# Order lists of all engines drawn up anew, and GpSimd's power in two instructions, in a two-layer macaron kernel

**Profiler page.** One profiled execution on the slowest core, in us unless ns is written; L12 is line 12 of the kernel. 1 busy time (PEld: TensorE's weight loads), 2 busy tenths in 40 slices (PEclk: granted clock), 3 DMA queues, 4 the chain that ended last, 5 costly groups with the idle time before them and its releaser, 6 DMA issues. The chain is left out here.

```text
span 1474.0 us, 27223 instructions
## 1 busy us (share of the span) xinstructions
PE 1260.9 (86%) x10352; PEld 733.0 (50%) x10352; DVE 950.3 (64%) x2923; ACT 724.7 (49%) x1245; POOL 420.0 (28%) x707
## 2 busy tenths in 40 slices
PE   5598778988788887998789987888888988889998
PEld 3254454446544465444554445544555434653456
DVE  6986487446983479634896448863488645874267
ACT  3166436644366444664346543565434654456543
POOL 1023102640026400263003630035300362016730
PEclk9799899999999999999999999899998999999999
DMA  3100001000010000100101000010010100011000
GB/s 118 43 2 1 8 22 44 1 8 16 8 52 1 8 22 9 44 1 8 29 2 45 1 8 23 4 48 1 8 30 1 44 2 1 1 51 44 2 1 15
DMA packets 37203, 28.78 MB, mean 20 GB/s; under 512 B 7960, under 2 KB 36304, under 8 KB 37072
## 3 DMA queue, kind: packets, MB, share of 16 engines
q1 hardware_dynamic: 37072, 27.04, 6.8%
HBM read 5.90 MB, written 2.10 MB: 5 GB/s over the span
## 5 line engine op out<-in xcount | busy, mean ns | idle before, releaser
L998 DVE TENSOR_REDUCE left<-bank 128x4 f32<-128x512 f32 x280 | 184.5, 682 | 28.5 <-PE bank L1262 26.7
L849 ACT ACTIVATE right<-bank 128x512 f32<-128x512 f32 x280 | 158.4, 596 | 89.0 <-PE bank L1372 80.3
L805 ACT ACTIVATE left<-bank 128x512 f32<-128x512 f32 x280 | 160.1, 598 | 82.8 <-PE bank L1283 81.3
L719 POOL TENSOR_SCALAR_AFFINE_SELECT left<-left 128x512 f32<-128x512 f32 (+1 forms) x144 | 82.8, 591 | 338.8 <-ACT left L805 303.3
L1196 PE MATMUL bank<-right,pairs 128*128 128x512 f16 x588 | 161.9, 398 | 11.9 <-DVE right L1077 5.8
L739 POOL TENSOR_SCALAR right<-right 128x1024 f32<-128x1024 f32 x168 | 153.0, 911 | 14.7
L1260 PE MATMUL bank<-left 128*128 128x512 f16 (+1 forms) x448 | 120.8, 319 | 34.5 <-DVE left L998 19.6
L719 POOL TENSOR_SCALAR_AFFINE_SELECT right<-right 128x256 f32<-128x256 f32 (+1 forms) x240 | 99.6, 427 | 161.0 <-ACT right L849 150.9
L1098 DVE SCALAR_TENSOR_TENSOR right<-bank,right 128x128 f32<-128x128 f32 x448 | 125.8, 342 | 11.8 <-PE bank L1348 6.9
L1398 PE MATMUL bank<-right 128*32 128x256 f32 (+3 forms) x1792 | 133.1, 435 | 0.0
L1348 PE MATMUL bank<-ew,right 128*128 128x128 f32 x896 | 120.5, 278 | 8.8 <-DVE right L1087 6.2
(11 more groups left out here) (276 smaller groups left out, 2254.6 us busy)
## 6 DMA issues: line engine op xcount, KB each, us to landing
right<-right SPq DMA_DIRECT2D x168, 64.0 KB, 2.0
left<-left SPq DMA_DIRECT2D x168, 32.0 KB, 1.8
left<-x_dram SPq DMA_DIRECT2D x7, 256.0 KB, 2.8
out_dram<-right SPq DMA_DIRECT2D x7, 256.0 KB, 2.3
left<-left SPq DMA_DIRECT2D x24, 64.0 KB, 2.0
right<-right SPq DMA_DIRECT2D x24, 32.0 KB, 1.9
wo<-wo_dram SPq DMA_DIRECT2D x1, 512.0 KB, 3.6
ew<-ew_dram SPq DMA_DIRECT2D x1, 512.0 KB, 4.7
```

The source lines that it names most:

```text
L719: return pool.affine_select(out=v, in_=v, compare_op=ALU.is_ge, fill=fill, base=0, pattern=[[0, heads], [1, P]], channel_multiplier=-1)
L805: act.activation(h.probs[:, g % 2, u * S:(u + 1) * S], ps[:, :], ACT.Exp).then_inc(h.act, 1)
L849: act.activation(h.wts[:, p % 2, u * S:(u + 1) * S], ps[:, :], ACT.Square, bias=1.0, scale=FEAT ** -0.5).then_inc(h.act, 1)
L998: dve.tensor_reduce(h.bmax[:, u * NT:(u + 1) * NT], ps[:, :].rearrange("p (b k) -> p b k", k=P), AX.X, ALU.max).then_inc(h.dve, 1)
```

**Timings so far.**

| what | value |
|---|---|
| median of 3 runs | 1472.24 us (1469.65 to 1478.45) |
| the profiled execution | 1475.7 us |
| its span, first to last instruction | 1474.0 us |
| mean granted TensorE clock | 0.953 of full speed |
| busy: PE, DVE, ACT, POOL | 86%, 64%, 49%, 28% of the span |

**Task.**

```python
x = x + 0.5 * L0_ffn(layernorm(x))      # low rank: 128 -> 32 -> 512, gelu, 512 -> 32 -> 128
x = x + L0_attn(layernorm(x))           # 16 heads of 8, causal softmax, its own layer norm, Wo
x = x + 0.5 * L0_ffn(layernorm(x))
x = x + 0.5 * L1_ffn(layernorm(x))      # shared expert + top 2 of 8 routed experts
x = x + L1_attn(layernorm(x))           # 16 heads, causal, weight (1 + q.k/4)^2 up to a factor, 64 values a head
x = x + 0.5 * L1_ffn(layernorm(x))

def layernorm(x, eps=1e-05):
    m = mean(x); v = var(x)
    return (x - m) / sqrt(v + eps)
```

**Patch.** It has two parts.

The first is in the layer norm. POOL's power, one instruction over the 128x4 variances, becomes two instructions over two tiles each, and each of them raises `rstd_ready`. `centre` waits before tiles 0 and 1 for the first and before tiles 2 and 3 for the second (its `wait_ge` passes over values that it has waited for already). PE still waits for all four tiles.

```diff
-                pool.tensor_tensor(h.rstd[:, :], h.vare[:, :], neghalf[:, :], ALU.pow).then_inc(h.rstd_ready, 1)
+                for t in range(0, NT, 2):
+                    pool.tensor_tensor(h.rstd[:, t:t + 2], h.vare[:, t:t + 2], neghalf[:, t:t + 2], ALU.pow)\
+                        .then_inc(h.rstd_ready, 1)
...
-                passed.wait_ge(h.rstd_ready, it * h.lns + k + 1)
                 for t in range(NT):
+                    passed.wait_ge(h.rstd_ready, (it * h.lns + k) * 2 + t // 2 + 1)
                     last = dve.tensor_scalar(h.ln[:, t, :], src[:, t, :], h.mv[:, t, 0:1], h.rstd[:, t:t + 1],
                                              ALU.subtract, ALU.mult)
```

The second part is a new string of L and R for each of the five engines, said to be worked out with the identity products counted in. The lists of each side, the table `WARM` and the instructions are the same; only the places at which left and right alternate move. One line of PE's string stands for all:

```diff
         "pe": """
-            LLLLRRRRLRLLRLRLRRLLLLRRRRLLLLLLLLLLLLLLLLLLRRRRRRRRRRRRLRLRRLRRRLLRRLRRLRLRRLLLRRRLLRRRLLLLRLLLRRLL
+            LLLLRRRRLRLLRLRLRRLLLLRRRRLLLLLLLLLLLLLLLLLLRRRRRRRRRLRRRRLLLRRRRLLLRRLRLRRRRRLLRRRLLRRRLLLLRLRLRLLR
```

More of the change, by code:

```diff
@@ new lines @@
+            RRRLRRLLLRLRRRRRLLLRLRRRLLLLLRRRRRLLLLRLLRLLRLLLRRLRRRRLRRLRLLLLLLLLRRRLLRLLLRLLLLLLLLLLLLRRLLRLLLRL
+            RLRLLRRLLRLLLLRRLLLRLLLLLLRRRLRRLLRLRLLRLLRLRRLLRLRLRRLLLLRRLRLLLRRLRLRRLRRRRRRRRLLLRRLRRRRRRRRLLLRR
+            LRRRLRLRLRRLRRRRRRRRRRLLLLRRLRLLLRRRLRRLLLRLRRRRLLLRLRRRLLLRLLRRRRRLLLLRRLLLLRLLLRRLRRRRLRRLRLLLLLLL
+            LRRRLRLLLRLLLLLLLLLLLLLLLRRLLRLRLRLLRLRRLLRLRRLLLRRRLLLLLLLLLLRLLLRRLLLRRRLRLLRRRRRRLLLLLLRRLLLRLRLL
+            RLRRLRRRRRRRRRLLLRRLRRRRRRLLLRRLRRRRRLRLRRLRRLRRRRRRRRLLLLRRRLRLLLRRRLRRLLLRLRRRRLLLRRRLRLLLRLLRRRRR
@@ new lines @@
+            LLLLRRLLLLRLLLRRRLRRRLRRLLRLLLLLLLRRRLLRLLLRLLLLLLLLLLLLLLRRRLLLRLRLRLLLRRLLRLLLRRLLLRRRLLLLRLLLRLRR
+            LLRLRLLRLRLRRLRLRLLRLLLRLLRLRRLRLLRLRRLRRRRRRRRLLLRRLRRRRRRRRLLLRRLRRRLRLRRLRRLRRRRRRRRRLLLLRRLRLLLR
+            RRLRRLLLRLRRRRLLRLLRRRRLLLLLLLLLRRRRRLLLRLLRLLRLRRRRRLRRRLRLLLLLLLLRRRLLLRLLLRLLLLLLLLLLLRRLRLRLRLRL
+            RRLLLLLLRLRRLLLLLLRLLLLLLLRRRLLLRLLLRLRLLRRRLLLRLRRLLLRRRLLRLRLLLRRRLRRRRRRRLLLRRRRLRRRRRRRRLLLRRLRR
+            RRLRRLLLRRRRRLLLLRRLRLRRRLRRRRRLLLLLRRRLRLLRLRRRRRRRRRLLLRLRRRRRLRRRLLRRLRRRRRRRLLLLLLRRRLLLRLLLLLLL
@@ new lines @@
+            RRRRRRRRRRRLRRRRLLRRRRLLRRRRRRRLLRRRRRRLLLLLLRRRRRRRRRRLRRRRRLLRRRLLLRLLLRRRLLRRRLRRLRLRLRRRRRLLRLLL
+            RLLLLLLLRRLRRRLRLRRLLRRRLLRRLLLLRLLLLRRLLLLLLLLLLLLLLLRRLLLLLLLLLLLRRRRRRLLLLLLLLRRRRRRLLLLLLLLLLLLL
+            LLLLLLLLLLLLLLLLLLLRRRRRRRRRRRRRRRRRRRRRRRRRLRRRRLLRRRRLRRRRLRRRLLRRRRRRLLLLLLRRRRRRRRRRLRRRRLLRRRRL
+            LLRLLLRRRLLRRRLRRLRLRLRRRRRLLLLRLLLRLLLRRLLLRLRRRRLRRLLRRLLRRLLLLRLLLLRRLLLLLLLLLLLLLLLRRLLLLLLLLLRR
+            RRRRLLLLLLRRRLLLLRRRLLLLLLLLLLLLLLLLLLLLLLLLLLLLLLLLRRRRRRRRRRRRRRRRRRRRRRRRRLRRRRRRRRLLLRRRRLRRRLLL
@@ new lines @@
+            LLRRRRRRLLLRRRRRRRRRRLRRRRRLLRRRLLLRLLLRRRLLRRLRLRRLRLRLRRRRLRLLLRLRLLLLRRLLLRLRRRLRRRLLRRLLRRLLLLRL
+            LLLRRLLLLLLLLLLLLLRRLLLLLLLLLLLLLRRRRRRLLRRRLLLLLLLLLLRRRLLLLLLLLLLLLLLLLLLLLLLLLLLLLRRRRRRRRRRRRRRR
+            RRRRRRRRRRLRRRRLLRRRRLLRRRRRRRLLRRRRRRLLLLLLRRRRRRRRRRLRRRRRLLRRRLLLRLLLRRRLLRRLRRRLLRRLRLRRRRLLLRLL
+            RLLLLRRLLLRLRRLRLLRRRRRLLRRLLLLRLLLLRRLLLLLLLLLLLLLRRLLLLLLLLLLLRRRRRRLLLLLLLLLLRRRRRRLLLLLLLLLLLLLL
+            LLLLLLLLLLLLLLLLLLRRRRRRRRRRRRRRRRRRRRRRRRRLRRRRLLRRRRLRRRRLRRRLLRRRRRRLLLLLLRRRRRRRRRRLRRRRLLRRRLLL
@@ new lines @@
+            RLRLLRRRLLRRLRLRLRLRLRRRRRLLLRLLLRLLRLLLLRRLRRRRLLLRRRRRLLRRLLLLRLLLLRLLLRLLLLLLLLLLLLRRLLLLLLLRRRRR
+            RLLLLLLRRRLLLLLLLLRRRLLLLLLLLLLLLLLLLLLLLLLLLLLLLLLLRRRRRRRRRRRRRRRRRRRRRRRRRRRRRLLLRRRRLRRRRRRRLLRR
+            RRRRLLLLLLLLLLRRRRRRRRRRRRRRRLLRRLLRLRLLLLRRLRRRRLRRLRRRLRRRRLRRLLRRRRRRLLLLLLRRLLLRRRRRLLLRRRRRRRRR
+            RRRRRRRRLLLLLLLLLLLLLLLLLLLLLLLLLLLLLLLLLLLLLLLLLLLLLLRRRRRRRRRRRRRRRRRRRRRRRRRRRRRRRRRLLLLLLLLLLLLL
+            RRRRLLRRRLLLRRRRRRLLLLLRRRRRRRRRRLRRRRRLRRLRLRLRRLRRRRLRRLRRRRLR
@@ L209 @@
         """,
         "act": """
[L211 to L214, removed]
+            LLLLRRRRLRLLRLRRLLLLLRRRRRLLLLLLLLLLLLLLLLLLLLRRRRRRRRRRRRRRRLLLLLLRRRRRRRRRLLRRLLRRRRLLLLLRRLLRLLRR
```

136 lines of the change are left out of this document (57 added, 79 removed).

**Forecast.** Bound: VectorE and TensorE alternating, with layer-norm chains both wait in. From 1475.7 us, halves -5 and orders -3 gave 1467.7; less 3.5 for the median of runs, 1464 us. Range 1448 to 1480 us.

**Effect.** Run time went down by 0.61%.

| | before | changed |
|---|---|---|
| median of 8 runs each | 1474.32 us (1469.65 to 1479.41) | 1466.44 us (1462.03 to 1469.69) |
| ratio, 95% interval | | 0.9939 [0.9917, 0.9961] |
| the profiled execution, its span | 1475.7, 1474.0 us | 1462.03, 1460.3 us |
| mean granted TensorE clock | 0.953 | 0.957 |

Three of the eight runs of before are those of the table ahead (median 1472.24 us), from which the forecast started. Medians are over all runs; four single runs of the experiments, far slower than the others of their kernel, are in them, move them by at most about 0.5 us, and are left out of the ratios.

A forecast was written before the change was run, and what follows sets the result against it.

The forecast's parts named there:

- The bound: VectorE and TensorE alternate in setting the pace; elsewhere each layer norm stands in a chain that both wait in.
- The half's price: Layer norm's power on GpSimd: a 128x2 half costs 0.60 us, so the last centre tile ends 0.32 us earlier.
- The passing on: Of 7.6 us gained at TensorE over 28 centre waits, two thirds reach the end: -5 us, ends -10 and +14.
- The masks queued behind the second half: GpSimd masks after the power start some 0.2 us later; GpSimd is 28% busy, so charged at nothing.
- Does the second power slow the two tiles beside it?: VectorE's centre tiles beside the second half: a power does not slow them, so nothing charged.
- The orders, -3 us: Reordered instruction lists on the engines: -3 us, bounded at -12 and +12, from TensorE's 58 us idle before maxima and scores.
- the second place: GpSimd around 660 us: one pair's mask and pass move behind A1's third norm's power; nothing, or under 1 us.
- A: Rival at every centre that waits: half a power costs as much as a whole one, 1478 us; chance 0.12.
- B: Rival: new orders win much, recovering a third of TensorE's 58 us before maxima and scores, 1448 us; chance 0.23.
- C: Clock rival: exchanged neighbours open TensorE waits that lower its granted clock, 20 us over six turns, 1487 us; chance 0.10.
- D: Rival: waits shift to each chain's next step and the end does not move, 1472 us; within the forecast's 0.55.
- the signs that the forecast named: Powers about 0.6 us, VectorE's wait for GpSimd about 27 us or less, TensorE's idle before transposes about 1.6 us.

The follow-up runs named there:

- The power twice: Changed kernel with a whole power made twice, the second waiting for the first, in place of the two halves: 1516.12 us, ratio 1.0301 to before.
- no power: Changed kernel with a 128x4 product in place of the power and one wait before centre, values not the reference's: 1450.13 us, ratio 0.9858 to before.
- the wait for both: Kernel before with the power in halves, old orders, but centre waits for the second half before its first tile: 1487.32 us, ratio 1.0105.
- the orders alone: Changed kernel with the power whole again and centre's one wait, keeping the new orders: 1473.3 us, ratio 1.0009 to before.
- the halves alone: Kernel before, old orders, with only the power split in halves and centre's two waits: 1460.45 us, ratio 0.9927; run again, 1462.33 us, ratio 0.9925.

**Why the prediction was right, and where it was not.**

**The bound** was read rightly: each norm is a chain that both engines wait in, and the time follows those chains. With a product in the power's place 22 us go.

**The half's price, 0.60 us,** was mis-sized: 0.69. The fixed part is 0.39 us, not the add's 0.20. The formula stands: with 0.69 the last tile comes at the later of 0.69 + 0.035 + 1.12 and 1.38 + 0.035 + 0.60, which is 2.015 against 2.16, so 0.15 us earlier; the rows show 0.16. The forecast 0.32 was twice that.

**The passing on, two thirds,** was too little. The power twice, no power and the wait for both pass on 0.96, 0.94 and 1.06 of the chain sum, counted from the kernel before; the first two, counted from the orders alone, pass on 1.06 and 0.81. With 0.15 us over 28 waits at about one for one, the term is -4 us, beside -5 forecast: two errors that cancel.

**"The masks queued behind the second half start some 0.2 us later; ... charged at nothing"** is the step that failed. I looked at how busy GpSimd is; I did not ask what the masks and their pass run beside, though the same paragraph had the price, 2.02 instead of 1.12 us in the earlier trace rows. Moved off `centre`, they give the halves another 2 to 5 us in the chain sum, and moving them alone gave 8.3 us. The halves were thus worth 10 to 12 us, not 5.

**"Does the second power slow the two tiles beside it?"** No, as forecast from the earlier trace rows: 70 tiles of the changed kernel ran beside a power alone, at 0.34 us each (0.33 to 0.35).

**The orders, -3 us,** were forecast with the wrong sign: about +4 with the halves, and alone +1.0 (interval -0.7 to +3.5 us), which is no gain. "The places I followed gave nothing" left out the place at 153 us, where VectorE now stands 3 us for TensorE ahead of a `centre`. Nor is it shown for the second place: the stretch of its norm is 3.69 us before and 4.81 with the orders alone, but 4.71 and 2.52 in the two profiles of the halves alone and 2.41 and 4.00 in those of the change, so no single profile tells what the move is worth. Which places and which engine's string make up the 4 us stays open.

**The rivals.** *A* is refuted: a half costs 0.69 us, under its turning point of 0.76, and work that scales is 0.62 of the whole power's 1.007 us. The price of an element in the Trainium skill, GPSIMD Engine Reference, section 3.1, about 2.6 cycles for a two-input operation, does not hold for a power: 0.14 to 0.16 us an element of a partition were measured. *B* is refuted by the orders alone. *C* did not come: no profile of the change is more than 0.007 off the clock of before. *D* is refuted, the end moves by 7.9 us.

So the total was right by luck: a halves' term that was too small by 5 to 7 us and an orders' term too favourable by 4 to 7 us nearly cancelled. Of the signs that the forecast named, VectorE's wait (26.4 us for "about 27") came true without proving its step: part of the wait moved into the middle of `centre`. The idle time before the transposes, forecast at about 1.6 us, stayed at 1.96.

**What to carry to other kernels.**

When an instruction is split so that its reader can begin earlier, work out when the reader's last piece ends, with the fixed part counted once per piece, and judge it by the time between two fixed points of the chain and not by the wait that shrank. Before charging queued work at nothing because its reader can wait, look at what it would run beside: here 0.7 us of useless work that kept masks and their passes off VectorE's tiles was worth 8 us. Look also at what a new order puts ahead of the step on which a chain depends: a step that waits for another engine made one stretch of 2.4 us into 4.7. And before a single place of a trace is made the reason, look for it in a second profile of the same kernel.

**What was not expected of the hardware.**

- GpSimd's power costs 0.55, 0.69 and 1.007 us for 128x1, 128x2 and 128x4, while a product or an add of 128x4 takes 0.20 us in all: of the fixed 0.39 us about half or more belongs to the power and not to the instruction.
- VectorE's four tiles of 128x128 take 1.12 us alone and 2.02 beside GpSimd's masks and their pass. A single tile takes 0.34 us alone and beside a power, 0.44 in the median beside masks alone, and up to 1.22 us when the pass (128x1024) holds it back; then it ends 0.08 us behind the pass. Of the tiles that began 0.09 us ahead of a pass some were held and some were not (0.34 us). Why the pass holds a tile and a power does not was not tried.
- 144 identity products that compute nothing are worth 14 to 16 us: without them the granted clock is 0.920 to 0.932 over six runs instead of 0.944 to 0.963 over 24.
